# Walk tables read by window rows, projections reordered, and two heads scaled in one instruction in a four-layer graph network

## The edit

1. The tables of both attention walks are laid out by window, so that a row holds all that a window needs, and an engine loads the values of a window at its start with one call. In the SAGE walks TensorE loads its two values of a step with one call.
2. In `project`, with products by tile, the turning of the next group moves from ahead of the group's products to before the fifth of its seven tiles, on TensorE and ScalarE, and the products by tile go through four PSUM banks and not two.
3. In `project` with scores to scatter (`starts`), VectorE hands over a group's scores before it norms the group after the next, not after.
4. In the first attention's walk VectorE scales two heads with one instruction, not two.

```diff
+        def loaded_values(kind, at, bounds):
+
+            why = "the walk tables are made on the chip from counts below these bounds"
+            _, values = nc.values_load_multi_w_load_instructions(at, engines=(kind,), skip_runtime_bounds_check_because=why)
+            return [nc.s_assert_within(value, low, high, skip_runtime_bounds_check_because=why)
+                    for value, (low, high) in zip(values, bounds)]
+
+        def window_values(kind, table, w, first, bounds):
+
+            last = first + len(bounds)
+            at = table[0:1, w, first:last] if isinstance(w, int) else table[0:1, bass.ds(w, 1), first:last].rearrange("o w k -> o (w k)")
+            return loaded_values(kind, at, bounds)
...
@@ project @@
+            banks = (pb[:, 0:CE], pb[:, CE:2 * CE], pd[:, 0:CE], pd[:, CE:2 * CE])
...
                     def step(i, b, left):
-                        if left > 1:
+                        if left > 1 and starts is None:
                             front(dve, i + 2)
                         dve.wait_ge(group_product.sem, group_product.past(i + 1))
                         post(dve, i, b)
+                        if left > 1 and starts is not None:
+                            front(dve, i + 2)
...
                         for t in range(NG):
                             if by_tile is not None:
+                                if t == 4 and left > 0:
+                                    turn(i + 1)
                                 ws, bias, n, _ = by_tile
 
-                                pe.wait_ge(tile_out.sem, tile_out.by_last_lap(i * NG + (t + 1 if t > 1 else 2 - t)))
-                                to = pb[:, t % 2 * CE:t % 2 * CE + n]
+                                pe.wait_ge(tile_out.sem, tile_out.by_last_lap(i * NG + (max(t, 1) if t < 3 else max(t - 1, 2))))
+                                to = banks[t % 4][:, 0:n]
...
-                        if left > 0:
+                        if left > 0 and by_tile is None:
                             turn(i + 1)
-                        multiply(i, b)
+                        multiply(i, b, left)
...
-                        if left > 0:
+                        if left > 0 and by_tile is None:
                             keep(i + 1, 1 - b)
                         if by_tile is not None:
                             for t in range(NG):
+                                if t == 4 and left > 0:
+                                    keep(i + 1, 1 - b)
                                 if t == NG - 2 and left > 1:
                                     scalar_front(act, i + 2)
                                 copy_product(i, t)
...
@@ SAGE walks, TensorE @@
-                        start = pe.value_load(at[:, :, 0:1].rearrange("o s k -> o (s k)"), min_val=0, max_val=(RG - 1) * GT * RW)
-                        need = pe.value_load(at[:, :, 1:2].rearrange("o s k -> o (s k)"), min_val=1, max_val=GN)
+                        start, need = loaded_values(mybir.EngineType.PE, at.rearrange("o s k -> o (s k)"), [(0, (RG - 1) * GT * RW), (1, GN)])
...
@@ first attention's walk, VectorE @@
+        STEP1 = [(0, (QR - 1) * QT * TW)] * QW
+        PLACE1 = [(0, (QW - 1) * QT)] * QW
+        AHEAD1 = [(0, ET), (1, QN), (0, QK)]
...
-                def weigh(s, b, beside=None):
-                    start = of_fine_step(dve, s, 0, (QR - 1) * QT * TW)
+                def weigh(s, b, start, beside=None):
                     after(dve, weights_kept, s + 1)
...
-                    for hd in range(2):
-                        ins = v.tensor_tensor(to[:, :, hd * D:(hd + 1) * D], rows,
-                                              to[:, :, 2 * D + hd:2 * D + hd + 1].broadcast_to([P, QT, D]), ALU.mult)
-                    ins.then_inc(row_scaled.sem, 1)
+                    v.tensor_tensor(to[:, :, 0:2 * D].rearrange("p t (h d) -> p t h d", d=D), rows.unsqueeze(2).broadcast_to([P, QT, 2, D]),
+                                    to[:, :, 2 * D:2 * D + 2].unsqueeze(3).broadcast_to([P, QT, 2, D]), ALU.mult).then_inc(row_scaled.sem, 1)
...
-                        tile = of_fine(dve, w + 1, QW, 0, ET)
+                        tile, _, back = window_values(mybir.EngineType.DVE, walk_rows1, w + 1, 3 * QW, AHEAD1)
+                    if here:
+                        starts = window_values(mybir.EngineType.DVE, walk_rows1, w, 0, STEP1)
...
@@ first attention's walk, ScalarE @@
-                def weigh(w, q, stage):
+                def weigh(w, q, start, k, stage):
                     s, b = w * QW + q, q % 2
-                    start = of_fine_step(act, s, 0, (QR - 1) * QT * TW)
-                    k = of_fine_step(act, s, 1, (QW - 1) * QT)
...
-                    parts = [partial(stage_flags, w + 1)] + [partial(stage_rows, w + 1, k) for k in range(QW)] if next_here else []
+                    parts = []
+                    if here:
+                        steps = window_values(mybir.EngineType.Activation, walk_rows1, w, 0, STEP1 + PLACE1)
+                    if next_here:
+                        *rows, tile, need = window_values(mybir.EngineType.Activation, walk_rows1, w + 1, 2 * QW, STEP1 + AHEAD1[0:2])
+                        parts = [partial(stage_flags, w + 1, tile, need)] + [partial(stage_rows, k, rows[k]) for k in range(QW)]
...
@@ second attention's walk, VectorE @@
+                        values = window_values(mybir.EngineType.DVE, walk_rows, w, 0, STEP2 + PLACE2 + BLOCK2)
+                        at, place, to = values[0:WT], values[WT:2 * WT], values[2 * WT:3 * WT]
...
@@ second attention's walk, ScalarE @@
-                    need = of_walk(act, w, WT + 1, 1, GN)
-                    tile = of_walk(act, w, WT, 0, ET)
+                    *rows, tile, need = window_values(mybir.EngineType.Activation, walk_rows, w, 3 * WT, STEP2 + AHEAD2[0:2])
...
+                        at = window_values(mybir.EngineType.Activation, walk_rows, w, 0, STEP2 + PLACE2)
```

More of the change, by code:

```diff
@@ L648, in turn, with multiply @@
                         ins.then_inc(group_turned.sem, 1)
-                    def multiply(i, b):
+                    def multiply(i, b, left):
                         pe.wait_ge(group_lhs.sem, group_lhs.past(i + 1))
@@ L689, in copy_product @@
                     def copy_product(i, t):
-                        n, b, buf = by_tile[2], t % 2, t % NS
+                        n, buf = by_tile[2], t % NS
                         act.wait_ge(tile_product.sem, tile_product.past(i * NG + t + 1))
@@ L693, in copy_product @@
                         act.wait_ge(tile_stored[buf].sem, tile_stored[buf].by_last_lap(use * 16 + 16))
-                        nc.scalar.copy(buffers[:, buf * CE:buf * CE + n], pb[:, b * CE:b * CE + n]).then_inc(tile_out.sem, 1)
+                        nc.scalar.copy(buffers[:, buf * CE:buf * CE + n], banks[t % 4][:, 0:n]).then_inc(tile_out.sem, 1)
                     def begin_groups():
@@ L1521, in build @@
         same1 = alpha_flat[:, at1:at1 + QS]
-        step_walk1 = alpha_flat[0:1, at1 + QS:at1 + 4 * QS].bitcast(I32).rearrange("o (s k) -> o s k", k=3)
-        window_walk1 = alpha_flat[0:1, at1 + 4 * QS:at1 + 4 * QS + 12 * QWN].bitcast(I32).rearrange("o (w k) -> o w k", k=12)
+        step_block1 = alpha_flat[0:1, at1 + QS:at1 + 2 * QS].bitcast(I32)
+        walk_rows1 = alpha_flat[0:1, at1 + 2 * QS:at1 + 2 * QS + 28 * QWN].bitcast(I32).rearrange("o (w k) -> o w k", k=28)
         total1 = [spare[:, b * YW:(b + 1) * YW] for b in range(2)]
@@ L1627, in _ @@
                         s = pair * 2 + b
-                        j = of_fine_step(sp, s, 2, NT - 1)
+                        j = sp.value_load(step_block1[0:1, bass.ds(s, 1)], min_val=0, max_val=NT - 1)
                         wait_apart(sp, block_stored.sem, block_stored.past(s * 32))
@@ L1675, in lay_walks @@
                     step(dve, v.tensor_scalar(walk_f1[0:1, 3, :], same1[0:1, :], float(NT - 1), None, ALU.min))
-                    v.tensor_copy(step_walk1[:, :, 2], walk_f1[0:1, 3, :])
+                    v.tensor_copy(step_block1, walk_f1[0:1, 3, :])
                     g_row = walk_f1[0:1, 0, :]
@@ L1687, in lay_walks @@
                     step(dve, v.scalar_tensor_tensor(out=mod, in0=whole_i, scalar=-float(QR), in1=both, op0=ALU.mult, op1=ALU.add))
[L1688 to L1692, removed]
+                    v.tensor_scalar(walk_rows1[:, :, 0:QW], walk_f1[0:1, 2, :].rearrange("o (w k) -> o w k", k=QW), float(QT * TW), None, ALU.mult)
+                    v.tensor_scalar(walk_rows1[:, :, 2 * QW:3 * QW], walk_f1[0:1, 3, :].rearrange("o (k w) -> o w k", w=QWN), float(QT * TW), None, ALU.mult)
+                    v.tensor_scalar(walk_rows1[:, :, 3 * QW], g_first, float(QT), None, ALU.mult)
+                    v.tensor_scalar(walk_rows1[:, :, 3 * QW + 1], g_first, float(QW), float(QN), ALU.add, ALU.min)
+                    v.memset(walk_rows1[:, 0:1, 3 * QW + 2], 0)
```

(96 more changed lines are left out.)

3 lines of the change are left out of this document (1 added, 2 removed).

## What the kernel has to compute

```python
h = jnp.maximum(_layernorm(x, axis=-1), 0.0)
x = x + _L0_gnn_ref(h, edge_index, ...)       # two SAGE convolutions: segment means over the edges
h = jnp.maximum(_layernorm(x, axis=-1), 0.0)
x = x + _L1_gnn_ref(h, edge_index, ...)       # attention, 4 heads
h = jnp.maximum(_layernorm(x, axis=-1), 0.0)
x = x + _L2_gnn_ref(h, ..., edge_index)       # attention, 2 heads
h = jnp.maximum(_layernorm(x, axis=-1), 0.0)
x = x + _L3_gnn_ref(h, ..., src, dst, edge_type_4)

# each attention:
e = jax.nn.leaky_relu(a_src[src] + a_dst[dst], 0.2)
m = jax.ops.segment_max(e, dst, num_segments=n)
e = jnp.exp(e - m[dst])
denom = jax.ops.segment_sum(e, dst, num_segments=n)
out = jax.ops.segment_sum(x[src] * (e / denom[dst])[..., None], dst, num_segments=n)
```

## Where the time went without the edit

| what | value |
|---|---|
| median of 3 runs | 5924.08 us (5915.43 to 5924.83) |
| the profiled execution's own time | 5918.01 us |
| its span | 5916.3 us |
| TensorE busy | 3311.7 us (56% of the span) |
| VectorE busy | 2935.2 us (50%) |
| ScalarE busy | 1891.2 us (32%) |
| GpSimd busy | 3914.0 us (66%) |

### Its profile

How to read it: one execution, slowest core, us unless ns; L and a number is a source line. 1 busy time by engine, 2 the same in 40 slices (tenths; PEclk the granted TensorE clock), 3 DMA queues, 4 the chain that set the end, 5 groups by cost and what they waited for, 6 DMA issues and landing times. The chain is left out here.

```text
span 5916.3 us, 100213 instructions
## 1 busy us (share of the span) xinstructions
PE 3311.7 (56%) x15772; PEld 2786.6 (47%) x15773; DVE 2935.2 (50%) x7620; ACT 1891.2 (32%) x6493; POOL 3914.0 (66%) x4083
## 2 busy tenths in 40 slices
PE   3445555544565535889899894344555563333332
PEld 3444455444555524667777644233444533333331
DVE  4233344434455665788888744344555552222221
ACT  2111111111122204667777653233444441111110
POOL 4777777677777657777776005777777317777776
PEclk8666777766767757999999995566677785555555
DMA  4222222212122123444443211222222134444443
GB/s 122 61 62 63 64 65 66 71 52 53 52 53 53 48 47 87 109 115 116 115 111 106 99 38 38 54 53 53 53 53 53 25 105 131 131 130 132 133 131 108
DMA packets 441904, 474.75 MB, mean 80 GB/s; under 512 B 131954, under 2 KB 337214, under 8 KB 441695
## 3 DMA queue, kind: packets, MB, share of 16 engines
q0 software_dynamic: 130464, 264.37, 18.5%
q1 hardware_dynamic: 184116, 146.31, 8.2%
q10 hardware_dynamic: 127227, 63.09, 3.6%
HBM read 315.46 MB, written 157.97 MB: 80 GB/s over the span
## 5 line engine op out<-in xcount | busy, mean ns | idle before, releaser
L1175 PE MATMUL pa<-arena,weighted 128*128 x4480 | 871.3, 370 | 843.6 <-POOLq L893 510.2
L1175 PEld LDWEIGHTS pa<-arena,weighted 128*128 128x128 f32 x4480 | 803.8, 275 | 899.7 <-issue 899.4
L422 POOL DMA_INDIRECT arena<-y_tab,slot x784 | 739.7, 944 | 442.7 <-ACT slot L514 233.7
L1592 POOL DMA_INDIRECT arena<-t_tab,src_idx x784 | 788.1, 1005 | 283.2 <-issue 225.0
L899 POOL DMA_INDIRECT arena<-h_tab,src_idx x784 | 742.2, 947 | 307.3 <-issue 232.5
L2478 POOL DMA_INDIRECT arena<-t_tab,src_idx x784 | 751.1, 958 | 244.9 <-issue 232.5
L899 POOL DMA_INDIRECT arena<-sage_tab,src_idx x784 | 739.9, 944 | 261.3 <-issue 227.7
L471 DVE TENSOR_TENSOR_SCAN scan_t<-mask,scan_t,pa 128x512 f32<-128x512 bf16 x196 | 250.8, 1280 | 736.8 <-PE pa L495 736.8
L495 PE MATMUL pa<-ident,arena 128*128 128x128 f32 x784 | 218.5, 434 | 603.3 <-DMA arena<-y_tab,slot 603.3
L2716 PE MATMUL pa<-weighted 128*128 128x130 f32 x2240 | 440.2, 377 | 77.7 <-ACT weighted L2798 51.1
L495 PEld LDWEIGHTS pa<-ident,arena 128*128 128x128 f32 x784 | 140.4, 217 | 681.3 <-DMA arena<-y_tab,slot 428.2
(11 more groups left out here) (515 smaller groups left out, 6572.2 us busy)
## 6 DMA issues: line engine op xcount, KB each, us to landing
gat_tab<-out_rows SPq DMA_DIRECT2D x248, 260.0 KB
scan_rows<-out_rows ACTq DMA_DIRECT2D x196, 256.0 KB, 3.7
arena<-t_tab,src_idx POOLq DMA_INDIRECT x1568
mask<-cut_row SPq DMA_DIRECT2D x196, 128.0 KB, 3.1
arena<-h_tab,src_idx POOLq DMA_INDIRECT x784
arena<-sage_tab,src_idx POOLq DMA_INDIRECT x784
y_tab<-arena SPq DMA_DIRECT2D x49, 256.0 KB, 2.3
arena<-y_tab,slot POOLq DMA_INDIRECT x784, 2.8
```

The lines of the kernel that those rows point to most:

```text
L422: nc.gpsimd.indirect_dma_start(out=rows(c, t), out_offset=None, in_=table[:, :], in_offset=bass.IndirectOffsetOnAxis(ap=slot[:, c, t:t + 1 ...
L1175: ins = nc.tensor.matmul(pa[:, b * CE:b * CE + RW], hot[b][:, t * P:(t + 1) * P], ring[:, bass.ds(start + t * RW, RW)], start=(t == 0), st ...
L1592: nc.gpsimd.indirect_dma_start(out=rows[:, g % QR * QT + t, :], out_offset=None, in_=t1_tab[:, :], in_offset=bass.IndirectOffsetOnAxis(ap= ...
```

## On the chip

About level: a run takes 0.17% less time than it did.

The changed kernel took 5912.76 us, the median of 17 runs (5911.2 to 5917.14); the kernel before, run beside it, 5924.08 us (17 runs, 5915.43 to 5929.19). The ratio is 0.9983, with a 95% interval of 0.9975 to 0.9990: faster by 11 us, where 42 were forecast.

What follows compares the result with a forecast made beforehand. GpSimd's gathers were taken to bound most of the span, except the back of the first attention's walk and the last projection. 5924 - 26 - 13 - 3 = 5882 us, range 5845 to 5915.

Steps and rivals of the forecast that it cites:

- the three terms of the sum: Forecast savings: 26 us in the first attention's walk, 13 in the last projection, 3 from scores before the next norm.
- The step that sums of the second attention's walk wait for gathers, so that batching its loads buys nothing: Second attention's walk: GpSimd, 75.8 us busy in 100 at 4200 us, sets the pace; batched table loads gain nothing.
- The step that batched loads and the joint scaling give 26 us in the first attention's walk: Back of that walk, 2700 to 3260 us: half of TensorE's 52 us idle comes back, 26 us.
- The step that turning amid the products gives 13 us in the last projection: Last projection: of TensorE's 27.6 us waiting for normalised rows, about 13 stays and 13 us is saved.
- The step that scores ahead of the next norm give 3 us: Projections that scatter scores: handing scores over before the next norm saves perhaps 3 us.
- The rival that a batch costs per register, 9 us a window on ScalarE: First attention's walk: 9 us in each of some 17 windows, 150 us, total about 6060 us; slower given 0.14.

## Afterwards

### Why the prediction was right or wrong

**The direction was right, but by luck: none of the three terms of the sum came out, and the one gain came from a step that the forecast had put at nothing.** The kernel got 11 us faster (5924.1 to 5912.8 us, 42 forecast). By the traces the three terms, forecast at -42 us together, came to +29: +1.7 in the first attention's walk, -1.0 in the last projection, and +28 for handing scores over ahead of the norm. Loading the second attention's walk tables by window shortened that walk by 39.5 us, and that is the main cause of the gain. In the first attention's walk batched loads and the joint scaling cancelled.

**The step that sums of the second attention's walk wait for gathers, so that batching its loads buys nothing: wrong, and the main cause of the gain.** The step rested on GpSimd being 75.8 us busy in 100 at 4200 us. That shows that the gathers are not held up; it does not show that the sums wait for them. A ring of 15 groups stands between. The trace has the walk's windows 26 to 40 us apart in the early part, which follows the gathers, and 23.1 us apart in the late part, which is the engines' own pace, slower than the gathers. The lag piled up in the ring without touching GpSimd and showed only at the end: sums ran on for 90.3 us after the last gather (4654.0 to 4744.3). With the batches the late windows take 20.9 us and the sums end 48.4 us after the last gather. With single loads put back in this walk alone the late windows took 23.0 us and the walk 1089.5 us, against 1046.8. From 3730 us to the walk's end VectorE's register loads fell from 552 with 169 us to 80 with 64 us, and ScalarE's from 548 with 152 us to 79 with 52 us. The change also leaves out most run-time assertions of the loaded values and much of the register arithmetic, which fell as much or more: from 208 to 72 us on VectorE and from 186 to 82 us on ScalarE. The kernel with single loads had all of these back (209 and 187 us of arithmetic), so what of the 40 us is the loads' own and what is theirs was not separated. The same step said that the two averaging walks gain nothing either, and there nothing speaks against it: they ended at 2060.5 us for 2056.1.

**The step that batched loads and the joint scaling give 26 us in the first attention's walk: half right, with the second half the wrong way round.** With the joint scaling undone and the batches kept, this walk took 1160.4 us, 24.7 less than before: the batches without it gave what was forecast for both. The joint instruction was to save VectorE 0.15 us a step; it saved about 0.07, since the records of the two it replaced overlap (1.22 us for 1.28). And it ate the gain: the walk with it took 1171 to 1187 us in three kernels, against 1159 and 1160 with two instructions. A gather that begins during the scaling is held until its end (all 80 that began 0.1 to 1.0 us into it were), so an instruction nearly twice as long holds it for longer: the mean gather rose from 1005 to 1064 ns. In the early part, where the sums do wait for gathers, that is the walk's pace: the first 14 windows took 20.5 us longer than before (38.1 us each for 36.6). The late part got shorter as forecast (17.9 us in all; 32.0 us a window for 33.6 where gathers no longer set the pace); with two instructions a late window took 32.4 us, so 0.4 of the 1.6 us is all that the joint instruction gave there. The forecast treated VectorE's instruction as a cost of VectorE alone.

On this the Trainium skill, "SBUF — State Buffer", section "Who interferes with whom", says that a VectorE instruction with two SBUF inputs contends with a GpSimd instruction that reads SBUF, and its section "Summary: rules for kernel authors" that the one that issues second is blocked until the first is done. The traces agree for the gathers, which read their indices from a table in SBUF: every long one ended 0.82 us after a scaling, whose two inputs lie in SBUF, and halving the instruction by tiles took the mean back to 993 ns. No run here shows the hold the other way round: the scalings that began up to 0.3 us after a gather took 1.22 us in the median, like the others.

**The step that turning amid the products gives 13 us in the last projection: wrong in effect.** The waits for normalised rows went as forecast, from 27.6 to 13.2 us. But 10.0 us came back as waits for a PSUM bank: ScalarE now has the turned rows' copy and the normalising between its copies of products. The forecast had no term for that. The stage gained 1.0 us (113.8 to 112.8). That ScalarE's order is the reason is read from the traces; no kernel isolated it.

**The step that scores ahead of the next norm give 3 us: wrong, they cost 28.** Before, VectorE normed the group after the next while TensorE was still multiplying, and in the second attention's projection the scatters ran nearly without gaps. With the order turned, the norm cannot start before the product is done; in that projection ScalarE, whose program has that norm's root ahead of its last two copies, stands still, and TensorE stands still for ScalarE's banks. Handovers came 14.3 us apart, against the 9 us that a group's scatters take, and the stage went from 80.2 to 99.2 us; the like stage of the first attention from 110.8 to 119.8. With only this order put back they took 79.4 and 111.4 us and the kernel 0.9911 of the time before. The forecast saw an earlier first handover and did not follow the six after it.

**The rival that a batch costs per register, 9 us a window on ScalarE: did not happen.** In the first attention's walk ScalarE's two batches, of 16 and 10 values, took about 1.0 and 1.5 us by the trace's load records, some 2.5 us a window, where the single loads had taken about 8.

### What to carry to other kernels

A gatherer that runs without gaps doesn't prove that its consumers wait for it: look at how long they run on after its last transfer, and at the period of their steps early and late, because a deep buffer hides the lag until the end. Before two VectorE instructions with both inputs in SBUF are made one, ask whether GpSimd issues gathers beside them and whether the gathers set the pace; of two short ones, the first holds a gather only until its own end, and the gather gets through while the second runs (so 46 of the 74 held with the scaling cut by heads). When an order is turned to send one thing earlier, follow a whole period of the loop through every in-order engine: the work that moved behind may be what another engine's next instruction stands on.

### What the runs showed of the hardware

An indirect gather on GpSimd took 0.94 us when nothing met it, and up to 2.04 us when a 1.22 us VectorE scaling did; it ended 0.82 us after the scaling. A VectorE instruction of 512 elements with one of its inputs in PSUM (the one-hot build, 0.68 us, run as often) is not seen to hold any: of 108 gathers that began during it in the kernel after 4 were long, and those ended 0.82 us after the scaling that followed.

A register load of one value took 0.28 us on ScalarE and 0.31 us on VectorE in the second attention's walk. Batches took 0.76 us for 3 values and 0.85 us for 12 on VectorE there, and 0.76 us for 6 and 0.56 us for 8 on ScalarE. In the first attention's walk, where two batches follow each other, the first and the second took 0.93 us (3 values) and 0.61 us (8) on VectorE, and 1.0 us (16) and 1.5 us (10) on ScalarE. That is more than one single load, from six values up far less than as many single ones, and it does not follow the count of values; what sets it stays open.

The first attention's walk with the same joint scaling took 1171.1, 1178.0 and 1186.8 us in three kernels that differ in other stages and, the last from the two others, in one assertion, with mean gathers of 1027, 1050 and 1064 ns. Which gathers meet a scaling depends on how the two run against each other, and that was not settled by anything tried here.
